# Eight cores, two transformer layers: score products by batch with the mask set once, inputs and every engine's order rearranged

## The chip, the cores and the metric

The kernel runs on one Trainium2 chip, on 8 cores in two dies of four (cores 0 to 3 and 4 to 7). Every core runs the same program on its own 4 of the 32 sequences; the cores exchange nothing. The metric is the device time of the slowest core in microseconds (us). Engines of a core: TensorE (PE; its weight loads are PEld), VectorE (DVE), ScalarE (ACT), GpSimd (POOL) and SyncE (SP), which here only issues DMA transfers. Each engine works through its own instructions in order, and waits on semaphores for the others.

## What is computed

The sizes: 32 sequences of 64 tokens, width 128; a core has 4 sequences, 256 tokens. The reference, cut to what matters:

```python
# x, ctx: (32, 64, 128)
x = x + tanh(g_xattn[0]) * attention(layernorm(x), ctx, ctx)     # 16 heads of 64; 128 learned
                                                                 # memory keys and values beside
                                                                 # the 64 of the own sequence
x = x + tanh(g_ffn[0])   * signed_ffn(layernorm(x))              # 256 -> 512 -> 512 -> 128, +-1 weights
x = x + tanh(g_xattn[1]) * recurrence(layernorm(x), ctx, ctx)    # 64 steps, one after the other
x = x + tanh(g_ffn[1])   * routed_experts(layernorm(x))          # 8 of 32 experts, and a shared one

# attention: scores over the 128 memory keys and the own 64 keys of each sequence
k_ext = concatenate([k_proj, mk]); v_ext = concatenate([v_proj, mv])
attn = softmax(q @ k_ext.T / sqrt(64)); out = attn @ v_ext @ wo

# recurrence, one step
r = decay * r + k_t * v_t
inp = (q_t * r) @ Wi.T + bi
gate = sigmoid(inp @ Wg.T + bg)
state = tanh((gate * state + (1 - gate) * inp) @ A.T + inp @ Bm.T)
out_t = state @ Wo.T + bo
```

## The kernel before

**Tiling.** The 64 positions of each sequence are cut into two halves of 32 (`NH` = 2). A half holds 4 sequences x 32 positions = 128 tokens, one tile of 128 partitions. Attention works on head pairs: `i = 8 * half + j`, with 8 pairs `j` of two heads, so 16 groups of scores. Half 0 goes through attention, the signed network (`T0`, `L1`, `L2`, `L3`), and the inputs of the recurrence (`T1`, `Wi`, `Wg`, `Z`). Then the recurrence starts, while the attention of half 1 ends and the signed network of half 1 is worked on between its steps. Step 32 needs the inputs of half 1. When the first 32 states are there, half 0 goes on to the experts (`ro`, `T2`, `logit`, then for 8 chunks of experts and the shared one `G` gate, `U` up, `Th` transposes, `dn` down) between the steps 32 to 63. Behind the last step the same comes for half 1 alone: that is the tail.

**A step of the recurrence** is a loop over three engines: PE multiplies the 4 gated columns by `half_a` (L907, 128x4), ACT takes tanh (L460), DVE gates the state (L648), and PE again. There are 63 such products behind the first state.

**A group of scores** (`scores`, L806 and L810). The banks `score_banks` hold for one head pair two times 256 columns: 128 of memory keys and 128 of own keys of two sequences (`NP` = 2 pairs of sequences). One product takes the 64 rows of a head, 64 query columns (two sequences of 32) and 256 key columns; there are 4 of them on four 64x64 quarters of the array (2 heads x 2 pairs of sequences). Since two sequences share a product, each query also meets the other sequence's keys. Two further bf16 products of 128 columns (`mask_l`, `mask_r`, L810) add a large number there, for each group again. Then DVE takes the extremes (L554), ACT the exponentials (L429), DVE the inverse sums (L558), POOL scales (L327), PE transposes (L817), DVE copies to `pt` (L563), PE multiplies by the values (L830 and L835), ACT copies to `o_t` (L435), and PE projects (L846).

**Order.** What stands in which place on each engine is set by tables of numbers (`PE_AT`, `ACT_AT`, `DVE_AT`, `POOL_AT`): for each stage a slot for each of its calls; all are sorted by slot and written out. An engine that meets a stage whose inputs aren't there waits, and all behind it in its table with it. Keep-warm products (`warm`, L761) multiply the identity into a bank that no one reads; `WARM_AT` gives bank and number for each such place, 127 products in all.

**Inputs.** SP issues the loads one behind the other: `head`, `front` (the context, the first two 128-column tiles of the key and query weights, and the memory keys of pairs 0 and 1), `wv`, `bv`, `mv`, the last four tiles of the key and query weights (two loads), `wo`, `signs`, `bo0`, `l1_w` and the rest. ACT issues three more at its start: tiles 2 and 3 of key and query weights, and the memory keys of pairs 2 to 7 into `keys`, which is laid out by pair, so that each piece is 512 bytes. POOL copies the memory keys of pairs 0 and 1 from `front` to `keys` (L322). DVE makes the halved recurrence weights `half_a` (L579) from `l1_w` in its slot 18 of the table, in the middle of the attention of half 0.

## Time and profile before

| | us |
|---|---|
| median of 3 runs | 150.43 (150.28 to 150.85) |
| the profiled execution, its own time | 150.05 |
| its span on the slowest core (core 3) | 148.5 |
| spans of the eight cores | 143.7 to 148.5 |

| engine on core 3 | busy us | share of the span | instructions |
|---|---|---|---|
| PE | 134.7 | 91% | 1039 |
| PEld | 108.9 | 73% | 1039 |
| DVE | 75.2 | 51% | 283 |
| ACT | 56.9 | 38% | 208 |
| POOL | 42.8 | 29% | 77 |

The span runs from the first to the last instruction of a core; 1.55 us of the execution lie around it. A row of the timeline gives the start, how long the merged pieces took together, engine, line, the tile written and those read, shapes and the number of pieces; in brackets stands the idle time before it and what ended it. A float32 product is recorded as two passes, so "x8" at L806 are 4 products; a transpose or an identity product is one pass. The ends of PE's pieces are modelled and overlap the next piece: what a piece costs is read from the start of one row to the start of the next.

### The profile page before, as it was taken

Reading aid. Unit: us, or ns where it says so; the run is one execution under the profiler, and the core shown is the slowest. Engines: PE = TensorE matmul, PEld = TensorE weight load, DVE = VectorE, ACT = ScalarE, POOL = GpSimd, SP = SyncE. Lnnn points to the kernel's source line nnn. Section 1 sums busy time; section 2 is a strip of 40 time slices with the busy share of each in tenths; the row PEclk is TensorE's granted clock in tenths of the full one; section 3 lists DMA queues with packets and bytes.
Section 4 is the critical chain, followed back from the end, with each engine's and each line's share of the span. In section 5 each row is a group of like instructions: output and inputs, shape, how many; then the busy total and the mean of one; then the engine's idle time right before and its main releaser. Section 6 shows DMA issues by size and latency. Waiting matters only on the chain.

```text
span 148.5 us, 3045 instructions; the slowest of 8 cores (143.7 to 148.5 us)
## 1 busy us (share of the span) xinstructions
PE 134.7 (91%) x1039; PEld 108.9 (73%) x1039; DVE 75.2 (51%) x283; ACT 56.9 (38%) x208; POOL 42.8 (29%) x77
## 2 busy tenths in 40 slices
PE   5699896999999979899899989998999898998993
PEld 5563554568659646788789979877898797987892
DVE  2546665784272796743431163468824310559720
ACT  2014492759251626633231312253754111035640
POOL 1230497696034336430100020100822000101830
PEclk9999999999999999999999996899999855579888
DMA  4999768940000000000000000000000000000000
GB/s 107 265 365 345 203 143 276 316 181 7 0 4 0 0 2 4 0 0 0 4 0 4 0 2 0 0 0 2 4 0 0 18 4 0 0 0 2 0 4 18
DMA packets 3903, 8.47 MB, mean 57 GB/s; under 512 B 496, under 2 KB 2352, under 8 KB 3504
## 3 DMA queue, kind: packets, MB, share of 16 engines
q1 hardware_dynamic: 2816, 7.62, 16.6%
q10 hardware_dynamic: 1072, 0.66, 1.6%
q8 instruction: 9, 0.15, 0.4%
q14 instruction: 6, 0.05, 0.1%
HBM read 8.14 MB, written 0.13 MB: 56 GB/s over the span
## 4 chain that ended last, share of the span: by engine, by line
PE 68%; DMA 10%; DVE 9%; ACT 4%; SPq 4%; issue 2%; POOL 0%; DVEq 0%; ACTq 0%; POOLq 0%
DMA l_w<-in_l_w 10%; PE score_banks L761 6%; PE bank L972 6%; PE score_banks L907 5%; PE bank L761 5%; PE bank L907 4%; PE bank L817 4%; PE bank L830 3%; PE score_banks L806 3%; PE bank L846 3%; PE score_banks L874 3%; PE bank L874 3%; PE score_banks L932 2%; PE score_banks L942 2%; PE bank L835 2%
## 5 line engine op out<-in xcount | busy, mean ns | idle before, releaser
L648 DVE SCALAR_TENSOR_TENSOR gated<-gate_th,state 128x4 f32<-128x4 f32 x63 | 11.5, 182 | 31.6 <-ACT state L460 31.2
L327 POOL TENSOR_TENSOR prob<-prob,inv_sum 128x256 f32<-128x256 f32 x32 | 19.3, 624 | 22.0 <-DVE inv_sum L558 21.8
L318 POOL TENSOR_TENSOR rstd<-mean_var,minus_half 128x1 f32<-128x1 f32 (+1 forms) x7 | 4.0, 573 | 49.2 <-DVE mean_var L503 49.2
L429 ACT ACTIVATE prob<-score_banks,row_min 128x256 f32<-128x256 f32 x32 | 14.9, 471 | 6.8 <-PE bank L817 6.1
L761 PE MATMUL bank<-ident 128*128 128x128 f32 x83 | 15.5, 321 | 1.8 <-POOL ident L312 1.8
L388 POOL TENSOR_TENSOR hid<-gu,chosen 128x256 f32<-128x256 f32 x16 | 9.6, 614 | 23.8 <-DVE chosen L694 18.9
L907 PEld LDWEIGHTS score_banks<-gated,half_a 128*128 128x128 f32 x64 | 11.7, 223 | 4.5 <-DVE gated L648 3.8
L563 DVE COPY pt<-bank 128x512 f32<-128x512 f32 x16 | 11.0, 687 | 7.7 <-PE bank L817 6.9
L761 PEld LDWEIGHTS bank<-ident 128*128 128x128 f32 x83 | 12.9, 181 | 2.1 <-issue 2.0
L907 PE MATMUL score_banks<-gated,half_a 128*128 128x4 f32 x64 | 11.9, 256 | 1.5 <-DVE gated L648 1.4
L460 ACT ACTIVATE state<-score_banks 128x4 f32<-128x4 f32 x32 | 5.7, 177 | 19.2 <-PE score_banks L907 19.1
L907 PE MATMUL bank<-gated,half_a 128*128 128x4 f32 x62 | 10.9, 246 | 1.5 <-DVE gated L648 1.3
L554 DVE TENSOR_REDUCE row_min<-score_banks 128x2 f32<-128x512 f32 x16 | 10.9, 684 | 2.4 <-PE score_banks L810 2.0
L907 PEld LDWEIGHTS bank<-gated,half_a 128*128 128x128 f32 x62 | 9.2, 188 | 3.5 <-DVE gated L648 2.6
L460 ACT ACTIVATE state<-bank 128x4 f32<-128x4 f32 x32 | 5.7, 177 | 15.5 <-PE bank L907 15.1
L806 PE MATMUL score_banks<-keys,q_t 64*64 64x256 f32 x128 | 10.6, 401 | 0.4 <-ACT prob L429 0.4
L761 PE MATMUL score_banks<-ident 128*128 128x128 f32 x44 | 10.7, 397 | 0.0
L817 PE MATMUL bank<-ident,prob 128*128 128x128 f32 x64 | 10.1, 280 | 0.3 <-DVE pt L563 0.3
L972 PE MATMUL bank<-expert,h_t 128*128 128x128 f32 x64 | 10.2, 299 | 0.0
L761 PEld LDWEIGHTS score_banks<-ident 128*128 128x128 f32 x44 | 8.9, 231 | 0.1
L972 PEld LDWEIGHTS bank<-expert,h_t 128*128 128x128 f32 x64 | 8.8, 208 | 0.1
L817 PEld LDWEIGHTS bank<-ident,prob 128*128 128x128 f32 x64 | 7.3, 144 | 1.2 <-POOL prob L327 0.4
(173 smaller groups left out, 252.2 us busy)
## 6 DMA issues: line engine op xcount, KB each, us to landing
expert<-in_gate_w SPq DMA_DIRECT2D x1, 1024.0 KB, 19.2
expert<-in_up_w SPq DMA_DIRECT2D x1, 1024.0 KB, 21.3
expert<-in_down_w SPq DMA_DIRECT2D x1, 1024.0 KB, 22.1
front<-in_front SPq DMA_DIRECT2D x1, 512.0 KB, 5.7
wv<-in_wv SPq DMA_DIRECT2D x1, 512.0 KB, 7.0
bv_bc<-in_bv SPq DMA_DIRECT2D x1, 512.0 KB, 8.0
mv<-in_mv SPq DMA_DIRECT2D x1, 512.0 KB, 9.0
wo<-in_wo SPq DMA_DIRECT2D x1, 512.0 KB, 11.6
```

The costliest lines, as they stand in the source:

```text
L327: nc.gpsimd.tensor_tensor(pb, pb, inv_sum[:, i % 2, q:q + 1].to_broadcast([P, 2 * P]), ALU.mult).wait_op(s_inv, i + 1, GE).then_inc(s_pn, 1)
L388: nc.gpsimd.tensor_tensor(hid[:, k % RING, :].rearrange("p (e i) -> p e i", i=I), gu[:, k % RING, :].rearrange("p (e i) -> p e i", i=I), c ...
L429: nc.scalar.activation(prob[:, i % 2, q, :], B_S[i % 2][:, q, 0:2 * P], ACT.Exp, bias=row_min[:, i % 2, q:q + 1], scale=-1.0, accum_out=ro ...
L460: nc.scalar.activation(of_step(state[:, h, :], t), of_step(B_Z[h][:, 0:TH], t), ACT.Tanh).wait_op(s_z, t + 1, GE).then_inc(s_st, 1)
L554: nc.vector.tensor_reduce(row_min[:, i % 2, :], B_S[i % 2][:, :, 0:2 * P], AX.X, ALU.min).wait_op(s_s, i + 1, GE).then_inc(s_mx, 1)
L563: nc.vector.tensor_copy(pt[:, i % 2].rearrange("p q n c -> p (q n c)"), B_T[:]).wait_op(s_t, i + 1, GE).then_inc(s_pt, 1)
L648: nc.vector.scalar_tensor_tensor(out=gated[:, t % 2, :], in0=of_step(gate_th[:, n // SH, :], n), scalar=1.0, in1=of_step(state[:, t // SH, ...
L761: nc.tensor.transpose(idle[:, 0:P], ident[:], ident[:])
L806: nc.tensor.matmul(B_S[i % 2][rows, e, 0:2 * P], q_t[hs, j, h, 2 * q:2 * q + 2].rearrange("p b s -> p (b s)"), keys[hs, j, 0:2 + q:1 + q, ...
L817: mm = nc.tensor.transpose(B_T[:, P * (2 * q + n):P * (2 * q + n) + P], prob[:, i % 2, q, P * n:P * n + P], ident[:]).wait_op(s_pn, NP * i ...
L907: nc.tensor.matmul(of_step(B_Z[t // SH][:, 0:TH], t), half_a[:, 0, :], gated[:, (t - 1) % 2, :], start=False, stop=True, skip_group_check= ...
L972: mm = nc.tensor.matmul(B_DN[:, 0:D], h_t[:, k % RING, P * i:P * i + P], expert[:, 2, P * m:P * m + P], start=m == 0, stop=False).wait_op( ...
```

## The change

- The group of scores is cut by sequence: 8 products of 64 rows x 32 query columns by 128 memory keys (L811 after), then 8 of 64 x 32 by the 64 keys of the own sequence (L815 after). No product meets a foreign key. The masked places are written once, ahead of all groups, by a new stage `mask` (2 products in each of two places), and no group writes there again.
- `keys` is laid out with the pairs inside, and the memory keys come by DMA straight to it: pairs 0 and 1 as the third load, pairs 2 to 7 as the seventh, both from SP. POOL's copy is gone, and so are ACT's three loads. Tiles 2 and 3 of key and query weights are one load (`wkq1`), tiles 4 to 7 another (`wkq2`); `front` is 384 KB, was 512.
- The tables of all four engines are new. There are 17 keep-warm places, were 42, with 74 products, were 127.
- The step's product could now be cut in two for steps named in `IN_TILES`; the tuple is empty, so every step is one product as before.
- ACT's first copy (`xt0`) and the wait for `head` are now stages of the table.

```diff
 WARM_AT = (before: 42 pairs; after:)
+WARM_AT = ((1, 24), (3, 2), (3, 4), (3, 3), (3, 4), (3, 4), (3, 4), (3, 4), (3, 4), (3, 4), (3, 3), (3, 2), (3, 1), (3, 1), (3, 3), (3,
+           4), (3, 3))
+IN_TILES = ()
...
-        keys = sb("keys", [P, HP, 1 + NP, P])
+        keys = sb("keys", [P, 1 + NP, HP, P])
...
                 sp.dma_start(front[:].rearrange("p n c -> p (n c)"), a["front"]).then_inc(s_front, 16)
+                sp.dma_start(keys[:, 0, 0:2, :], a["mk_t"][:, 0:2, :]).then_inc(s_mk0, 16)
+                sp.dma_start(wkq1[:], a["wkq1"]).then_inc(s_w1, 16)
                 sp.dma_start(wv[:], a["wv"]).then_inc(s_wv, 16)
                 sp.dma_start(bv_bc[:], a["bv"].partition_broadcast(P)).then_inc(s_bv, 16)
+                sp.dma_start(keys[:, 0, 2:HP, :], a["mk_t"][:, 2:HP, :]).then_inc(s_mk, 16)
                 sp.dma_start(mv[:], a["mv"]).then_inc(s_mv, 16)
-                sp.dma_start(w_rest[:, 1, CUTS[1]], a["wk"][:, CUTS[1]]).then_inc(s_wk[1], 16)
-                sp.dma_start(w_rest[:, 0, CUTS[1]], a["wq"][:, CUTS[1]]).then_inc(s_wq[1], 16)
+                sp.dma_start(wkq2[:], a["wkq2"]).then_inc(s_w2, 16)
...
-                nc.gpsimd.tensor_copy(keys[:, 0:2, 0, :], mk_front.rearrange("p (j k) -> p j k", k=MEM)).wait_op(s_front, 16, GE).then_inc(s_mk0, 1)
...
-                act.dma_start(w_rest[:, 1, CUTS[0]], a["wk"][:, CUTS[0]]).then_inc(s_wk[0], 16)
-                act.dma_start(w_rest[:, 0, CUTS[0]], a["wq"][:, CUTS[0]]).then_inc(s_wq[0], 16)
-                act.dma_start(keys[:, 2:HP, 0, :], a["mk_t"]).then_inc(s_mk, 16)
...
+                def mask(n):
+
+                    pe.wait_ge(s_mask, 2 + B + 2)
+                    for e in range(2):
+                        nc.tensor.matmul(B_S[n][:, e, P:2 * P], mask_l[:], mask_r[:], start=True, stop=True)
+
...
-                    for q in range(NP):
+                    for b in range(B):
                         for e in range(2):
-                            hs, rows = slice(DK * e, DK * e + DK), slice(2 * SH * q, 2 * SH * q + 2 * SH)
-                            nc.tensor.matmul(B_S[i % 2][rows, e, 0:2 * P],
-                                             q_t[hs, j, h, 2 * q:2 * q + 2].rearrange("p b s -> p (b s)"),
-                                             keys[hs, j, 0:2 + q:1 + q, :], start=True, stop=False)
-                    for e in range(2):
-                        mm = nc.tensor.matmul(B_S[i % 2][:, e, P:2 * P], mask_l[:], mask_r[:], start=False, stop=True)
+                            hs, rows = slice(DK * e, DK * e + DK), slice(SH * b, SH * b + SH)
+                            nc.tensor.matmul(B_S[i % 2][rows, e, 0:P], q_t[hs, j, h, b], keys[hs, 0, j, :], start=True, stop=True)
+                    for b in range(B):
+                        for e in range(2):
+                            hs, rows, of = slice(DK * e, DK * e + DK), slice(SH * b, SH * b + SH), slice(S * (b % 2), S * (b % 2) + S)
+                            mm = nc.tensor.matmul(B_S[i % 2][rows, e, P + of.start:P + of.stop], q_t[hs, j, h, b],
+                                                  keys[hs, 1 + b // 2, j, of], start=True, stop=True)
                     mm.then_inc(s_s, 1)
```

What the tables move is told by the orders. **PE, from the first transposes to the second group of scores.** L755 (L757 after) are the values, `xt` products are queries, `front` with `w_rest` or `wkq` are keys. Before:

```order
L761 MATMUL bank<-ident 128x128
L769 MATMUL bank<-front,w_rest 128x256
L767 MATMUL bank<-xt,front 128x256
L755 MATMUL bank<-wv,front 128x512
L806 MATMUL score_banks<-keys,q_t 64x256 x4
L810 MATMUL score_banks<-mask_r,mask_l 128x128 x2
L767 MATMUL bank<-xt,front 128x256
L755 MATMUL bank<-wv,front 128x512
L806 MATMUL score_banks<-keys,q_t 64x256 x4
L810 MATMUL score_banks<-mask_r,mask_l 128x128 x2
```

and after:

```order
L757 MATMUL bank<-wv,front 128x512
L768 MATMUL bank<-xt,front 128x256
L770 MATMUL bank<-front,wkq 128x256
L811 MATMUL score_banks<-keys,q_t 32x128 x8
L815 MATMUL score_banks<-keys,q_t 32x64 x8
L811 MATMUL score_banks<-keys,q_t 32x128 x8
L815 MATMUL score_banks<-keys,q_t 32x64 x8
L757 MATMUL bank<-wv,front 128x512
L770 MATMUL bank<-xt,wkq 128x256
```

The second group of scores now follows the first at once, and the mask products aren't in the groups.

**PE, from the gate product of half 0 (L894 before, L900 after) to the first step (L907 before, L916 after).** L817 (L823) are transposes of probabilities, L830 and L835 (L836 and L841) the values by probabilities, L846 (L852) the projection, L900 and L901 (L906 and L907) the products `Z`. Before:

```order
L894 MATMUL bank<-inp,l_w 128x128
L806 MATMUL score_banks<-keys,q_t 64x256 x4
L810 MATMUL score_banks<-mask_r,mask_l 128x128 x2
L830 MATMUL bank<-pt,mv 64x128 x2
L835 MATMUL bank<-pt,v_own 64x64 x4
L817 MATMUL bank<-ident,prob 128x128 x4
L806 MATMUL score_banks<-keys,q_t 64x256 x4
L810 MATMUL score_banks<-mask_r,mask_l 128x128 x2
L900 MATMUL bank<-inp,l_w 128x128
L901 MATMUL bank<-drive,half_a 128x128
L817 MATMUL bank<-ident,prob 128x128 x4
L846 MATMUL bank<-wo,o_t 128x128
```

and after:

```order
L900 MATMUL bank<-inp,l_w 128x128
L823 MATMUL bank<-ident,prob 128x128 x4
L836 MATMUL bank<-pt,mv 64x128 x2
L841 MATMUL bank<-pt,v_own 64x64 x4
L906 MATMUL bank<-inp,l_w 128x128
L907 MATMUL bank<-drive,half_a 128x128
L836 MATMUL bank<-pt,mv 64x128 x2
L841 MATMUL bank<-pt,v_own 64x64 x4
L916 MATMUL bank<-gated,half_a 128x4
```

Both groups of scores have left the stretch; all 16 groups now stand ahead of the transpose `T1`.

**PE, at the end of the recurrence.** L972 (L982 after) are the down products of the experts and L953 (L963) the transposes of `hid`. Before, these rows stand around the last steps:

```order
L761 MATMUL score_banks<-ident 128x128 x4
L907 MATMUL score_banks<-gated,half_a 128x4 x2
L761 MATMUL score_banks<-ident 128x128 x3
L907 MATMUL score_banks<-gated,half_a 128x4
L915 MATMUL score_banks<-l_w,state 128x128
L761 MATMUL score_banks<-ident 128x128 x10
L853 MATMUL score_banks<-ident,x_n 128x128
L761 MATMUL score_banks<-ident 128x128 x6
L920 MATMUL score_banks<-route,x_f 128x32
```

and after:

```order
L982 MATMUL bank<-expert,h_t 128x128 x2
L916 MATMUL score_banks<-gated,half_a 128x4
L963 MATMUL score_banks<-ident,hid 128x128 x2
L916 MATMUL score_banks<-gated,half_a 128x4 x2
L925 MATMUL score_banks<-l_w,state 128x128
L982 MATMUL bank<-expert,h_t 128x128 x4
L859 MATMUL score_banks<-ident,x_n 128x128
L982 MATMUL bank<-expert,h_t 128x128 x2
L930 MATMUL score_banks<-route,x_f 128x32
```

The identity products there are gone, and down products of half 0 stand behind the last step.

## Rows read from the trace of the kernel before

**Rows 1.** Spans of cores: span and mean granted TensorE clock

```profile
core 3: 148.5 us, clock 0.927
core 7: 143.7 us, clock 0.988
```

**Rows 2.** Timeline of PE, core 3: start us, us, pieces, [idle before]; value products

```profile
32.56 0.44 PE L830 MATMUL bank<-pt,mv 128*64 128x128 f32 x4
32.83 0.40 PE L835 MATMUL bank<-pt,v_own 128*64 128x64 f32 x8
33.16 0.66 PE L817 MATMUL bank<-ident,prob 128*128 128x128 f32 x4
```

**Rows 3.** The same timeline, two groups of scores one behind the other

```profile
40.29 0.66 PE L806 MATMUL score_banks<-keys,q_t 64*64 64x256 f32 x8
...
41.10 0.66 PE L806 MATMUL score_banks<-keys,q_t 64*64 64x256 f32 x8
41.70 0.28 PE L810 MATMUL score_banks<-mask_r,mask_l 128*128 128x128 bf16 x2
41.82 0.31 PE L853 MATMUL bank<-ident,x_n 128*128 128x128 f32 x1
```

**Rows 4.** Timelines of PE in the attention of half 0: a wait on core 3

```profile
23.93 0.67 PE L769 MATMUL bank<-front,w_rest 128*128 128x256 f32 x2 [1.32 <-DVE keys L550]
```

**Rows 5.** The same on core 0, a wait for the memory keys

```profile
18.76 0.66 PE L806 MATMUL score_banks<-keys,q_t 64*64 64x256 f32 x8 [1.46 <-DMA keys<-in_mk_t]
```

**Rows 6.** Chain that ended last, core 3: start us, us, what; around the first wait

```profile
6.83 15.51 DMA l_w<-in_l_w
22.37 0.36 DVE half_a L579 x2
```

**Rows 7.** Timeline of PE, core 3: from `Wg` of half 0 to the first step

```profile
56.56 0.39 PE L894 MATMUL bank<-inp,l_w 128*128 128x128 f32 x2
...
59.66 0.44 PE L900 MATMUL bank<-inp,l_w 128*128 128x128 f32 x2
...
60.82 0.36 PE L907 MATMUL bank<-gated,half_a 128*128 128x4 f32 x2
```

**Rows 8.** Timeline of PE, core 3: a step with one up product behind it

```profile
98.43 0.39 PE L907 MATMUL score_banks<-gated,half_a 128*128 128x4 f32 x2
98.67 0.68 PE L942 MATMUL bank<-expert,x_f 128*128 128x256 f32 x2
99.28 0.38 PE L907 MATMUL score_banks<-gated,half_a 128*128 128x4 f32 x2
```

**Rows 9.** Timeline of PE, core 3: ten identity products ahead of `T0` of half 1

```profile
72.45 0.39 PE L907 MATMUL bank<-gated,half_a 128*128 128x4 f32 x2
72.70 1.29 PE L761 MATMUL bank<-ident 128*128 128x128 f32 x10
73.92 0.33 PE L853 MATMUL score_banks<-ident,x_n 128*128 128x128 f32 x1
```

**Rows 10.** Groups of DVE with shapes apart: busy us, mean ns | idle before

```profile
L648 DVE SCALAR_TENSOR_TENSOR gated<-gate_th,state 128x4 f32<-128x4 f32 x63 | 11.5, 182 | 31.6 <-ACT state L460 31.2
L707 DVE TENSOR_TENSOR gu<-silu,bank 128x256 f32<-128x256 f32 x8 | 3.4, 421 | 0.3
```

**Rows 11.** Timeline of PE, core 7: first step, last step, `ro`, first gate product of half 1

```profile
62.08 0.36 PE L907 MATMUL bank<-gated,half_a 128*128 128x4 f32 x2
...
122.74 0.39 PE L907 MATMUL score_banks<-gated,half_a 128*128 128x4 f32 x2
123.39 0.77 PE L915 MATMUL score_banks<-l_w,state 128*128 128x128 f32 x2 [0.27 <-ACT state L460]
...
127.38 0.68 PE L932 MATMUL score_banks<-expert,x_f 128*128 128x256 f32 x2
```

**Rows 12.** Timeline of PE, core 3: ten identity products behind `ro`, then `T2`

```profile
126.11 2.34 PE L761 MATMUL score_banks<-ident 128*128 128x128 f32 x10
128.24 0.42 PE L853 MATMUL score_banks<-ident,x_n 128*128 128x128 f32 x1
```

More of the change, by code:

```diff
@@ L102 @@
[L102 to L108 removed]
+    mask=(2, 5), keys=(1, 4, 9, 15, 19, 23, 26, 31), tr_x=(3,), queries=(6, 8, 13, 16, 18, 22, 27, 37), values=(7, 12, 14, 17),
@@ new lines @@
+    scores=(10, 11, 20, 24, 29, 33, 36, 42, 45, 50, 58, 60, 65, 76, 82, 83), tr_p=(21, 25, 30, 34, 39, 43, 48, 51, 59, 66, 75,
+    79, 86, 90, 98, 104), out=(28, 32, 35, 41, 44, 49, 52, 55, 62, 81, 84, 91, 93, 100, 102, 110), proj=(38, 40, 46, 47, 53, 54,
+    56, 57, 80, 88, 95, 96, 106, 107, 108, 112), T0=(61, 117), L1=(63, 64, 120, 122), L2=(67, 68, 69, 70, 71, 72, 73, 74, 126,
+    128, 130, 132, 136, 138, 140, 142), L3=(77, 78, 146, 147), T1=(85, 155), Wi=(87, 158), Wg=(89, 162), Z=(92, 167), step=(94,
@@ L135, in build @@
         cols = head[:, NH * D:NH * D + NCOLS]
-        front = sb("front", [P, 4, FRONT])
-        ctx_t, wk_front, wq_front, mk_front = (front[:, n, :] for n in range(4))
+        front = sb("front", [P, 3, FRONT])
+        ctx_t, wk_front, wq_front = (front[:, n, :] for n in range(3))
         ident = sb("ident", [P, P])
@@ L170, in build @@
         carried = sb("carried", [P, T])
-        w_rest = sb("w_rest", [P, 2, HD - FRONT])
+        wkq1 = sb("wkq1", [P, 2, FRONT])
+        wkq2 = sb("wkq2", [P, 2, REST])
         wv = sb("wv", [P, HD])
@@ L489, in _ @@
                 }
-                nc.scalar.activation(xt0[:], B_T[:, 0:T], ACT.Copy, scale=-0.5).wait_op(s_tr, 1, GE).then_inc(s_xnt, 1)
                 run(stages, ACT_AT)
@@ L906, in step @@
                     t = n + 1
-                    nc.tensor.matmul(of_step(B_Z[t // SH][:, 0:TH], t), half_a[:, 0, :], gated[:, (t - 1) % 2, :], start=False, stop=True,
-                                     skip_group_check=True).wait_op(s_gs, t, GE).then_inc(s_z, 1)
+                    parts = 2 if n in IN_TILES else 1
+                    for c in range(parts):
+                        cs = slice(P // parts * c, P // parts * c + P // parts)
+                        mm = nc.tensor.matmul(of_step(B_Z[t // SH][cs, 0:TH], t), half_a[:, 0, cs], gated[:, (t - 1) % 2, :], start=False,
+                                              stop=True, skip_group_check=True).wait_op(s_gs, t, GE)
+                    mm.then_inc(s_z, 1)
                 def recurrence_out(h):
@@ L976, in _ @@
                 stages = {
-                    "warm": warm, "keys": project_keys, "tr_x": transpose_first, "queries": project_queries, "values": values, "scores": scores,
+                    "warm": warm, "keys": project_keys, "tr_x": transpose_first, "queries": project_queries, "values": values, "mask": mask, "scores": scores,
                     "tr_p": transpose_probs, "out": outputs, "proj": output_projection,
@@ L1041 @@
         "in_head": lay(np.concatenate([xs[c], cols, np.zeros((P, HEAD - NH * D - NCOLS), cols.dtype)], axis=1)),
-        "in_front": lay(np.concatenate([cs[c].T, wk[:, :FRONT], wq[:, :FRONT], mk_t[:, :2].reshape(P, -1)], axis=1))} for c in range(NCORES)]
+        "in_front": lay(np.concatenate([cs[c].T, wk[:, :FRONT], wq[:, :FRONT]], axis=1))} for c in range(NCORES)]
     nc = build_program()
```

96 lines of the change are left out of this document (44 added, 52 removed).

## The prediction

> **What bounds the kernel now.** I read the spans of the cores first, then PE's timeline from start to end on the slowest core and on the fastest, then the chain of waits around PE's few idle stretches, then DVE's groups. All cores run one program, yet their spans lie 4.8 us apart, and the ends go with the granted clock: 143.7 us at 0.988 against 148.5 us at 0.927 [rows 1]. The program falls into three parts. *Front*, up to the first step of the recurrence at 60.8 us on core 3 [rows 7]: PE goes from piece to piece, and its waits are few. *Recurrence*: 63 small products, each waiting for DVE, which waits for ACT, which waits for PE. With one product of 256 columns behind it a step takes 0.85 us (98.43 to 99.28) [rows 8]; I take that as the floor, set by the loop and not by PE's load. On core 7 the 62 gaps take 60.66 us (62.08 to 122.74) [rows 11], against 62 x 0.85 = 52.7 at the floor: 8.0 us are more than the loop needs. *Tail*: from `ro` (123.39) on, PE, DVE and POOL share the experts of half 1 alone; it lasts 143.7 - 123.4 = 20.3 us on core 7. So a microsecond of PE work is worth one in the front, little between two steps if the gap stays under 0.85, and one in the tail.
>
> **Score groups.** Before, a group costs 0.81 us where another cut of the array follows (40.29 to 41.10) and 0.72 where a full product follows (41.10 to 41.82); most are followed by value products, so I take 0.77. Of it 0.60 are the 4 products up to the mask's first pass (41.10 to 41.70) [rows 3]. Those 4 products are 8 passes of 256 columns; they lie side by side on the four quarters, since 0.60 for two rounds leaves 0.30 for a round. The changed group has two rounds of 128 columns and two of 64 on eight tiles, if eight lie side by side as four do: 192 columns where there were 256, so 0.60 x 192 / 256 = 0.45, and no mask. Lower bound 0.45. Upper bound: nothing in this trace is cut to 32 columns, and the nearest rows are the value products, 8 passes of 64 columns in 0.33 us (32.83 to 33.16) [rows 2], 0.041 us each; 32 passes at that pace are 1.31 us. I take 0.50: the 64x64 row is the same kind of work with the same two row halves, and the value products have two tiles, not eight, to overlap. 16 groups x (0.77 - 0.50) = **-4.3 us**, all of it ahead of the first step.
>
> The Trainium skill ("TensorE: Matmul & The Clock Gate", section "Measured speedup vs the span model") says that products on different tiles overlap, with about 4 ns more for each tile, up to 16 tiles. The trace agrees as far as four tiles [rows 3]; by that rule the group would stay near the 0.45 of the lower bound.
>
> **Other PE work in the front.** The mask is written in two places, 0.12 us each by the second mask row (41.70 to 41.82) [rows 3]: +0.25. Thirteen value groups instead of eleven stand ahead of the first step, each 0.27 + 0.33 = 0.60 (32.56 to 33.16) [rows 2]: +1.2. Two identity products fewer at 0.12 (ten in 1.22) [rows 9]: -0.25. Sum with the scores: **-3.1 us**.
>
> **Loads.** On core 3 PE stood 1.32 us for `keys` of DVE [rows 4]. DVE stood in front of `half_a`, which waits for `l1_w`, landed at 22.3 us [rows 6]; behind it were the copy to `pt` and that key tile. The new table puts `half_a` behind the whole attention of half 0, just ahead of the first step: **-1.3 us**. On core 0 it is another wait, 1.46 us for the memory keys of pairs 2 to 7 [rows 5], issued last of ACT's three in pieces of 512 bytes. They are now seventh on SP in pieces of 3 KB, behind 2.0 MB, ahead of `mv` and `wkq2`, and they are needed at the third group. A core had one of the two waits or the other, so this saving is not summed twice. What can be late next is `wkq2`, needed ahead of the third group, and the last bytes of 3.4 MB. Nothing in the rows prices it but the waits of the same kind: 0 to 1.5 us. POOL's copy and ACT's three issues go at no gain, since no PE piece waited for them.
>
> **From `Wg` to the first step.** 59.66 - 56.56 = 3.1 us pass between `Wg` and `Z` [rows 7], with two score groups, a value group and a transpose group in between, while the gate needs only one ACT and one DVE piece. Both score groups are now ahead; the work is shifted, not removed, so I count it in the PE work above and not again. It makes the front less exposed to one late piece: if PE idles 0.5 to 1 us where the normalisations of the signed network are awaited, the idle places are the same as before. For new ones I give back 0.2. Front: -3.1 - 1.3 + 0.2 = **-4.2 us**, the first step at 56.6 on core 3.
>
> **Recurrence.** Between first and last step the order loses two value groups (1.2 us), 35 identity products (85 to 50, 4.2 at 0.12), six down products, one shared down product and one transpose (1.6 at 0.22 for a two-pass product, by 0.12 for a pass). That is 7.0 us of PE work, but most of it lay under the floor. The visible cases are like that of rows 9: a gap with ten identity products puts the next piece 1.47 us behind the step. Against this, DVE has what it had: eight gaps hold two pieces of 421 ns [rows 10] and the gating of 182, 1.02 us, 0.17 over the floor each; the normalisations and the choice of experts put four or five small pieces in a gap six times, which I take at the 1.47 of rows 9 less 0.85, 0.6 each, at most; two gaps with 0.88 of PE work, 0.25 over each. Remaining excess 1.4 + 3.6 + 0.5 = 5.5, and some 1.0 for the last transposes of half 1's attention, against 8.0 now: **-1.5 us**. Bounds: 0 if DVE holds every long gap, -4 if the small pieces fit under the floor. The undivided step is what it was: 0.
>
> **Tail.** Behind `ro` 16 identity products (1.9 us) give way to six down products (6 x 0.24 = 1.4), under the same wait for the normalisation; a transpose and the shared down product of half 0 (0.35) now stand among the products of half 1. **0**, within 0.5.
>
> **Sum.** 150.05 - 4.2 - 1.5 = 144.35 for the profiled execution (its span and 1.55 us around it). The median of the runs is 0.38 above it, so **144.7 us**.
>
> **Rivals.**
>
> *Narrow passes don't overlap eightfold.* Each pass has a price of its own. At the pace of the value rows, 0.041 us [rows 2], a group costs 1.31, 16 x 0.81 = 13 us more than I count: 157.7 us. It decides the sign from 0.50 + 5.7 / 16 = 0.86 us a group, 27 ns a pass. For it: twice as many instructions per group as in any row, and no row with 32 columns. Against it: the 64x64 passes overlap fully. Chance 0.10. A milder form at 25 ns, 0.80 us a group, gives 144.7 + 4.8 = 149.5, about no change; chance 0.06.
>
> The same page of the skill (section "Wait — 56ns, not 53.3ns?") puts the floor from one start to the next at about 25 ns however few the columns; by that rule it would be this milder form. No row here has passes so short that they could show it.
>
> *The clock.* The keep-warm products go from 127 to 74, and there are none behind the step where half 1's expert work hasn't begun: steps there have one pair of transposes or nothing behind them. Ten identity products took 1.22 us at the full level, 2.4 GHz [rows 9], and 2.13 us behind `ro` on core 3 [rows 12], near the lower one, 1.2 GHz, after a stretch with only steps and 4 such products each. From the first step to the end core 3 takes 148.5 - 60.8 = 87.7 us and core 7 143.7 - 62.1 = 81.6 [rows 1, 7, 11]: the clock is worth up to 6 us. The slowest core has this already; if every core falls to the lower level sooner and longer, half as much again is lost, 147.7. Chance 0.15.
>
> *The front isn't PE's.* If exponentials and scaling set the pace, faster scores only make PE wait. Then the loads' 1.3 and the recurrence's 1.5 are left: 147.6. For it: PE's slack shrinks by a tenth. Against it: in the attention of half 0 the only waits over 0.4 us are those of rows 4 and 5. Chance 0.15.
>
> *A load is late* (`wkq2`): +1.5, 146.2. Chance 0.04.
>
> **Numbers.** Forecast 144.7 with chance 0.50, its own range 142.5 to 146.5 (groups at 0.45 to 0.60, recurrence 0 to -4). Eight in ten: below lies little, above I go to the milder form of the first rival and leave out its full form: **142.0 to 149.5**. 0.5% is 0.75 us, about what a measurement of this kernel can tell from no change. Faster: 0.50 + 0.15 + 0.15 + 0.04, less a little for their upper ends, 0.81; same 0.07; slower 0.12.
>
> **What would show it.** A group of scores (first L811 to the next line) at 0.45 to 0.55 us; above 0.86 the first rival holds. No wait over 0.5 us for loads on PE between 8 and 40 us. First step at 56 to 58 us on all cores. Last less first step about 59 us on a core with full clock. From `ro` to the end 20 to 21 us at full clock. If the first step comes at 59 or later with groups of 0.5, the front isn't PE's; if clocks are under 0.93 on most cores, it is the clock. It would be wrong if gains in the front come back as waits at the norms of the signed network, or if DVE holds more gaps than I count.

## The result and the profile after

| | before | after |
|---|---|---|
| median of the runs, us | 150.47 (4 runs, 150.28 to 150.85) | 146.57 (4 runs, 145.76 to 146.91) |
| the profiled execution | 150.05 | 146.91 |
| spans of the eight cores | 143.7 to 148.5 | 141.5 to 145.3 |
| first step, mean of the cores | 61.85 | 62.20 |
| first step to last step | 62.31 | 59.18 |
| last step to the end | 22.35 | 21.68 |

The ratio after to before is 0.974, with a 95% interval of 0.969 to 0.979. Some executions of every kernel are slower, with the cores of one die at a lower granted clock, and the ratios in this text leave those out. The forecast was 144.7 with a range of 142.0 to 149.5. The sign is right and the time lies in the range, but the parts of the sum came out otherwise: the front, which was to give 4.2 us, gives nothing (61.85 to 62.20); the recurrence gives 3.1 where 1.5 was expected, and the tail 0.7 where nothing was.

PE's timeline of the changed kernel, core 2, says why the front gives nothing. Columns as before.

```profile
17.70 0.45 PE L811 MATMUL score_banks<-keys,q_t 64*32 64x128 f32 x16
17.94 0.32 PE L815 MATMUL score_banks<-keys,q_t 64*32 64x64 f32 x16
18.19 0.66 PE L823 MATMUL bank<-ident,prob 128*128 128x128 f32 x4
...
25.97 0.42 PE L811 MATMUL score_banks<-keys,q_t 64*32 64x128 f32 x7
31.65 0.44 PE L811 MATMUL score_banks<-keys,q_t 64*32 64x128 f32 x5 [5.26 <-issue]
...
32.45 1.22 PE L770 MATMUL bank<-xt,wkq 128*128 128x256 f32 x2
...
64.41 0.39 PE L916 MATMUL bank<-gated,half_a 128*128 128x4 f32 x2 [0.28 <-DVE gated L650]
```

A group takes 18.19 - 17.70 = 0.49 us, which is the 0.50 of the forecast against the 0.81 and 0.72 of [rows 3]. But in the seventh group PE stops for 5.26 us between two products of one line, and the profile names nothing that it waits for ("issue"). Every core has this stop at the same product, of 1.84 to 5.26 us (core 0 a second one of 0.71), 3.1 us on average. Behind it the granted clock is at its lower level for a while on seven cores; core 1, whose stop of 1.84 us is the shortest, stays at 1.00. The windows of core 2 (from:to, us, busy time of each engine with instructions, granted clock, DMA share, GB/s):

```profile
26.40:31.60 5.20, 0.00 (x0) 0.00 (x0) 0.43 (x2) 0.49 (x3) 3.10 (x4) 0.91 0.92 295
31.60:38.00 6.40, 6.35 (x85) 5.30 (x87) 2.19 (x4) 1.76 (x6) 1.19 (x2) 0.54 0.47 196
38.00:44.00 6.00, 6.00 (x130) 4.99 (x130) 3.51 (x8) 4.79 (x17) 2.97 (x6) 1.00 0.01 3
```

PE stands while the DMA engines are 92% busy with the expert loads, and then works at 0.54 of the clock, near the lower level of 1.2 GHz: the pair at 32.45 takes 1.0 us to the next piece, where such a pair takes 0.4 to 0.5 at 1.00. The DMA queues of core 2, packets, MB and share of the 16 engines, first from 18.5 to 29 us, then from 29 to 31.6:

```profile
q1 hardware_dynamic: 850, 1.58, 73.3%
q14 instruction: 1, 0.01, 0.2%
...
q1 hardware_dynamic: 115, 0.85, 90.5%
q8 instruction: 1, 0.02, 2.7%
```

Between 18.5 and 29 us the queue q8 "instruction" moves nothing, then one packet (its record in the trace starts at 29.07 and has 16 KB), and PE goes on at 31.65. On every core the stop ends 2.2 to 3.1 us after such a packet began.

### The profile page after: what moved, and what is told of

Its sections match the earlier page's. It is cut to its first block, busy times and chain, and to the rows that moved or that the text cites. A ratio compares the mean times of both kernels' runs of the same rounds, so it can differ in the third digit from the quotient of the medians.

```text
span 145.3 us, 3651 instructions; the slowest of 8 cores (141.5 to 145.3 us)
## 1 busy us (share of the span) xinstructions
PE 127.8 (88%) x1342; PEld 103.6 (71%) x1342; DVE 75.0 (52%) x283; ACT 56.9 (39%) x208; POOL 42.3 (29%) x76
## 4 chain that ended last, share of the span: by engine, by line
PE 75%; DVE 9%; issue 6%; DMA 5%; ACT 2%; SPq 1%; DVEq 0%; ACTq 0%
PE bank L982 7%; PE score_banks L916 7%; PE bank L916 6%; PE bank L823 6%; DMA wv<-in_wv 5%; PE bank L770 4%; PE bank L836 4%; PE score_banks L811 4%; PE bank L852 3%; PE score_banks L880 3%; PE bank L763 3%; PE bank L952 3%; PE bank L757 3%; PE bank L942 3%; PE bank L880 2%
## 5 line engine op out<-in xcount | busy, mean ns | idle before, releaser
L650 DVE SCALAR_TENSOR_TENSOR gated<-gate_th,state 128x4 f32<-128x4 f32 x63 | 11.1, 176 | 31.1 <-ACT state L463 30.9
L916 PEld LDWEIGHTS score_banks<-gated,half_a 128*128 128x128 f32 x64 | 11.2, 217 | 9.8 <-DVE gated L650 9.5
L916 PE MATMUL score_banks<-gated,half_a 128*128 128x4 f32 x64 | 12.9, 272 | 3.1 <-DVE gated L650 2.9
L763 PE MATMUL bank<-ident 128*128 128x128 f32 x74 | 13.7, 324 | 1.8 <-POOL ident L316 1.8
L916 PEld LDWEIGHTS bank<-gated,half_a 128*128 128x128 f32 x62 | 9.2, 188 | 5.8 <-DVE gated L650 4.5
L463 ACT ACTIVATE state<-bank 128x4 f32<-128x4 f32 x32 | 5.7, 178 | 19.0 <-PE bank L916 18.5
L916 PE MATMUL bank<-gated,half_a 128*128 128x4 f32 x62 | 11.6, 258 | 1.7 <-DVE gated L650 1.7
L811 PE MATMUL score_banks<-keys,q_t 64*32 64x128 f32 x256 | 8.1, 294 | 5.3 <-issue 5.3
L763 PEld LDWEIGHTS bank<-ident 128*128 128x128 f32 x74 | 11.4, 181 | 1.7 <-issue 1.7
L982 PE MATMUL bank<-expert,h_t 128*128 128x128 f32 x64 | 12.5, 338 | 0.0
L982 PEld LDWEIGHTS bank<-expert,h_t 128*128 128x128 f32 x64 | 11.0, 245 | 0.1
L823 PE MATMUL bank<-ident,prob 128*128 128x128 f32 x64 | 10.7, 293 | 0.0
L811 PEld LDWEIGHTS score_banks<-keys,q_t 64*32 64x32 f32 x256 | 3.3, 108 | 7.7 <-issue 6.9
L420 ACT ACTIVATE q_t<-bank,neg_q 128x256 f32<-128x256 f32 x8 | 3.8, 475 | 11.6 <-PE bank L770 9.1
L823 PEld LDWEIGHTS bank<-ident,prob 128*128 128x128 f32 x64 | 7.7, 152 | 0.8 <-POOL prob L330 0.2
```

The costliest lines, as they stand in the source:

```text
L463: nc.scalar.activation(of_step(state[:, h, :], t), of_step(B_Z[h][:, 0:TH], t), ACT.Tanh).wait_op(s_z, t + 1, GE).then_inc(s_st, 1)
L650: nc.vector.scalar_tensor_tensor(out=gated[:, t % 2, :], in0=of_step(gate_th[:, n // SH, :], n), scalar=1.0, in1=of_step(state[:, t // SH, ...
L763: nc.tensor.transpose(idle[:, 0:P], ident[:], ident[:])
L811: nc.tensor.matmul(B_S[i % 2][rows, e, 0:P], q_t[hs, j, h, b], keys[hs, 0, j, :], start=True, stop=True)
L823: mm = nc.tensor.transpose(B_T[:, P * (2 * q + n):P * (2 * q + n) + P], prob[:, i % 2, q, P * n:P * n + P], ident[:]).wait_op(s_pn, NP * i ...
L916: mm = nc.tensor.matmul(of_step(B_Z[t // SH][cs, 0:TH], t), half_a[:, 0, cs], gated[:, (t - 1) % 2, :], start=False, stop=True, skip_group ...
```

## Experiments

TensorE's records are counted below in order of start (weight loads, products and its own semaphore instructions), the record at which PE goes on after a stop named "issue". In the changed kernel it is 699 on all cores.

**e1_experts_late.** The changed kernel, its expert loads later.

```diff
                 sp.dma_start(route_w[:], a["route_w"]).then_inc(s_wr, 16)
+                sp.wait_ge(s_st, 1)
                 for n, w in enumerate(("gate_w", "up_w", "down_w")):
```

> The changed kernel with one wait more on SP: the three expert loads of 1 MB each (gate_w, up_w, down_w) are issued only when the first state of the recurrence is there, not at the start. In the changed kernel PE stands still on every core in the seventh group of scores, for 1.84 to 5.26 us, with nothing that it waits for (issue), at the same instruction (5 of L811 behind 7), while the DMA engines are full of the expert loads. Theory A (code is late): PE's next block of instructions comes by DMA in a packet of 16 KB and stands in line behind the loads. Then with the expert loads gone from that stretch the standstill goes or shrinks under 0.5 us on every core, the first step comes at 57.5 to 59 us instead of 60.5 to 64.4, and the kernel takes 143.0 to 144.5 us, 2 to 3.5 less than the changed one (146.6). The loads are needed only near 90 us, so they cost nothing. Theory B (the form): narrow products themselves, or a wait at that place, make PE stand. Then the standstill stays at 2 to 5 us at the same place and the time stays at 146.6.

Measured 141.08 us (139.69 to 142.88), 0.936 of before (0.927 to 0.945), 5.5 us less than the changed kernel. The first step comes at 55.84 to 57.35 on all cores, mean 56.53; the forecast for core 3 had been 56.6. The seventh group on core 2 is whole, and the next piece follows at once:

```profile
25.89 0.45 PE L812 MATMUL score_banks<-keys,q_t 64*32 64x128 f32 x16
26.14 0.32 PE L816 MATMUL score_banks<-keys,q_t 64*32 64x64 f32 x16
26.39 0.70 PE L771 MATMUL bank<-xt,wkq 128*128 128x256 f32 x2
```

Theory A holds. The gain is larger than I gave it: the first step is 5.7 us earlier for a stop of 3.1. From the first group of scores to the first step a core of the changed kernel takes 5.6 us longer on average (50.0 for 44.4); 3.3 of it is idle time of PE, and 2.2 are pieces that take longer, in a stretch where the clock is at its lower level for 4.4 us on average. (Core 1, without a slow stretch, still loses 0.9 in its pieces, which stays open.)

The packets' own times show why the block was late. In the changed kernel the packet ahead of the stop begins 5.1 to 8.4 us after PE passed record 443, one block earlier; here it begins 1.3 to 2.7 us after it. With narrow groups PE needs 5.4 us for these 256 records, so a packet that begins 5.1 us late is too late, and one that begins 2.7 us late is not. The kernel before had late packets too, 6.2 to 10.0 us after record 187 (one block before 443), but with wide groups it needs 12.2 us or more for these 256 records, and never stood still.

**e4_experts_at_group_7.** The same line, but `sp.wait_ge(s_s, 7)`: the loads start where the stop was.

> The changed kernel with the same three expert loads issued by SP when the seventh group of scores is there, near 26 us. Theory A (code is late): the standstill in the seventh group goes, since nothing stands in line there any more, and the next blocks of PE's code, fetched between 26 and 40 us, are late instead: a standstill of 0.5 to 3 us at another place, some 250 recorded instructions further (near 32 to 36 us), perhaps one more behind it; the time lies between the kernel with the loads held back to the recurrence and the changed one, 144.5 to 146.5. Theory B (the form): the standstill stays in the seventh group, 2 to 5 us, and nothing new comes; 146.6.

Measured 145.54 us (144.26 to 154.01), 0.966 of before (0.955 to 0.977). The stop leaves the seventh group and ends 8.5 to 11.4 us later on all eight cores, with 2.27 to 3.95 us. Core 0:

```profile
36.69 0.30 PE L816 MATMUL score_banks<-keys,q_t 64*32 64x64 f32 x13
39.27 0.30 PE L816 MATMUL score_banks<-keys,q_t 64*32 64x64 f32 x3 [2.27 <-issue]
```

It moved 512 records, from 699 to 1211, not the 250 that I expected; the block at 955 came in time, perhaps since it was asked for before the loads filled the engines (its packet begins at 26.8 to 29.6 us). The place is tied to the loads, and not to the product.

**e2_wide_groups.** The changed kernel with the groups of before (4 wide products, two mask products):

```diff
-                    for b in range(B):
-                        for e in range(2):
...
+                    for q in range(NP):
+                        for e in range(2):
+                            hs, rows = slice(DK * e, DK * e + DK), slice(2 * SH * q, 2 * SH * q + 2 * SH)
+                            nc.tensor.matmul(B_S[i % 2][rows, e, 0:2 * P],
+                                             q_t[hs, j, h, 2 * q:2 * q + 2].rearrange("p b s -> p (b s)"),
+                                             keys[hs, 0:2 + q:1 + q, j, :], start=True, stop=False)
+                    for e in range(2):
+                        mm = nc.tensor.matmul(B_S[i % 2][:, e, P:2 * P], mask_l[:], mask_r[:], start=False, stop=True)
```

> The changed kernel, order and loads as they are, with the groups of scores of before: 4 products of 64 query columns by 256 key columns and two mask products in each group (the mask stage stays and is overwritten). It is the score change alone, undone. A group costs 0.77 again by the rows of before, against 0.50 in the changed kernel: 16 x 0.27 = 4.3 us more PE work in front of the first step. Theory A (code is late): a group has 20 recorded instructions instead of 64, PE reaches the same number of instructions some 10 us later, when the loads are done, and the standstill of 1.84 to 5.26 us goes; first step at 61 to 62.5 us on all cores, the time 146.5 to 148.5: the narrow form's gain was nearly eaten by the standstill. Theory B (order or loads make PE stand, not the number of instructions): the standstill stays, first step at 64 to 67, 150 to 151.

Measured 146.08 us (144.01 to 146.59), 0.965 of before (0.951 to 0.978); that and the changed kernel's 0.974 can't be told apart. By theory A I had expected the stop to go, and it did not: four cores (0, 2, 5, 6) have one of 1.51 to 3.43 us, at record 443, from some 28 to 32 us on. Core 5:

```profile
28.17 0.28 PE L815 MATMUL score_banks<-mask_r,mask_l 128*128 128x128 bf16 x2
31.88 0.92 PE L770 MATMUL bank<-xt,wkq 128*128 128x256 f32 x2 [3.43 <-issue]
```

The new order with wide groups comes to an earlier block limit while the loads run; here the packet begins 9.5 to 11.1 us after record 187 on these four cores and 4.0 to 6.8 on the others. 443 + 256 = 699, and 699 + 512 = 1211; core 0's second stop in the changed kernel is at 955 = 699 + 256. So the stops stand on a grid of 256 records.

**e3_before_narrow.** The kernel before, its order and loads, with the narrow groups alone:

```diff
                         pe.wait_ge(s_mask, 2 + B + 2)
+                        for n in range(4):
+                            nc.tensor.matmul(B_S[n // 2][:, n % 2, P:2 * P], mask_l[:], mask_r[:], start=True, stop=True)
...
-                    for q in range(NP):
...
+                    for b in range(B):
+                        for e in range(2):
+                            hs, rows = slice(DK * e, DK * e + DK), slice(SH * b, SH * b + SH)
+                            nc.tensor.matmul(B_S[i % 2][rows, e, 0:P], q_t[hs, j, h, b], keys[hs, j, 0, :], start=True, stop=True)
...
```

> The kernel before, with its order and its loads, and only the groups of scores changed to the narrow form, with the mask set once ahead of the first group. It is the score change alone. Without a standstill 16 x 0.27 = 4.3 us less would make 146.1. Theory A (code is late): PE reaches the same number of instructions near 26 us here too, while the expert loads run, and stands still for 2 to 4 us within one group of scores; first step at 59.5 to 62, time 147.5 to 150. Theory B (the new order or loads make PE stand): no such standstill, first step at 57 us, time 146.0 to 146.5.

Measured 154.59 us (152.93 to 156.45), where before took 150.17: the narrow form alone makes this kernel slower, and more than theory A had said (147.5 to 150). The record gives no interval for this difference. The trace shows the reason: all eight cores stop at record 443, near 24 us, for 0.92 to 8.05 us, and the first step comes at 63.1 to 71.7. Core 6:

```profile
32.08 0.46 PE L808 MATMUL score_banks<-keys,q_t 64*32 64x128 f32 x7 [8.05 <-issue]
```

**e5_wide_late, e6_before_narrow_late, e7_before_late.** These close the square: wide groups in the new order, narrow groups in the old one, and the kernel before as it was, each with the wait of the first experiment ahead of the expert loads and no other edit.

> The changed kernel with the wide groups of scores of before (4 products by 256 key columns and two mask products in each group) and with the three expert loads held back until the first state. Beside the kernel with narrow groups and the same late loads (141.1 us, first step at 55.8 to 57.4) it prices the score change without the standstill. Theory A1 (the front is PE's, the score term was right): 16 x 0.27 = 4.3 us more in front of the first step, which comes at 60.2 to 61.7; time 144.5 to 146.0; no standstill over 0.5 us with issue as its reason. Theory A2 (DVE, ACT and POOL set the pace of the front in part): narrow groups bring less than they save on PE, the first step comes at 57 to 59.5 and the time is 142 to 144.

> The kernel before, its order as it was, with narrow groups and the mask set once, and the three expert loads held back until the first state. With early loads it stood still for 0.9 to 8 us at its recorded PE instruction 443, and took 154.6. Theory A (code is late) says the standstill goes. What is left then tells what the narrow groups are worth in the old order: if PE sets the pace, 16 x 0.27 = 4.3 us less than before, first step at 57 to 58 and 146 us; if the other engines do (with early loads PE's wait for DVE ahead of T1 grew from 0.95 to 1.53 us, where four groups had become shorter), 0.5 to 2.5 us less, first step at 59 to 61 and 148 to 149.5. I take the second. Theory B (narrow products make PE stand): 150 or more.

> The kernel before with nothing changed but the three expert loads held back until the first state. No core of it stands still for its code, since it reaches the recorded PE instructions 443 and 699 later. Theory A (code is late): the late loads change nothing or next to nothing, 149.5 to 150.5; perhaps the waits of 1.3 to 1.8 us for keys and memory keys stay as they are, since those loads stand ahead of the expert loads in the same queue. Theory C (late loads help by themselves, through less traffic for everything else): 147 to 149, and the gain seen with narrow groups is then not the standstill alone.

| order and loads | groups | expert loads | us | first step, mean | stops named issue |
|---|---|---|---|---|---|
| before | wide | at the start | 149.9 to 150.5 | 61.85 | none |
| before | narrow | at the start | 154.6 | 66.92 | 8 cores, 0.92 to 8.05 |
| before | wide | late | 150.3 | 61.99 | none |
| before | narrow | late | 150.2 | 62.12 | 4 cores, 0.61 to 1.95 |
| after | wide | at the start | 146.1 | 61.99 | 4 cores, 1.51 to 3.43 |
| after | narrow | at the start | 146.6 | 62.20 | 8 cores, 1.84 to 5.26 |
| after | wide | late | 142.9 | 58.15 | none |
| after | narrow | late | 141.1 | 56.53 | none |

The kernel before gains nothing visible in its front from late loads (theory A; its ratio, 0.990 from 0.981 to 0.999, is too near 1 to build on). In the old order with narrow groups and late expert loads I had expected no stop, but four cores keep one at record 443. PE comes to it near 23 us, when the other loads end; why the packet is late there, with the DMA engines only 0.3 to 0.7 busy on cores 0 and 7 from 20 to 24 us, no run shows.

The worth of the narrow form is read on cores without a stop or a load wait, from the first group of scores to the first step: 46.96 us before, 46.70 in the new order with wide groups, 44.39 with narrow ones. So it is 2.3 us on the path. PE itself saves more: the group falls from 0.742 to 0.498 us on average (11.88 against 7.97 us for 16), 3.9 us; but PE's idle time there grows from 1.38 to 2.45 us, and the pieces beside the groups take 0.5 us more, most of it in the transposes of probabilities (7.38 for 6.99). In the old order such cores (4 and 6) show 46.68 and 46.45, a gain of 0.3 and 0.5, and their idle time is 4.03 and 4.85 where it was 2.14. The rows of core 0 of the kernel before with narrow groups and late loads:

```profile
24.99 0.34 PE L809 MATMUL score_banks<-keys,q_t 64*32 64x128 f32 x7 [1.78 <-issue]
...
54.91 0.33 PE L857 MATMUL bank<-ident,x_n 128*128 128x128 f32 x1 [1.52 <-DVE x_n L521]
```

The wait ahead of `T1` was 0.95 with wide groups, on every core of the kernel before: DVE's chain sets the time there.

**e8_values_in_halves.** The first experiment, with the value weights in two loads.

```diff
+                sp.dma_start(wv[:, 0:HD // 2], a["wv"][:, 0:HD // 2]).then_inc(s_wv, 16)
                 sp.dma_start(keys[:, 0, 0:2, :], a["mk_t"][:, 0:2, :]).then_inc(s_mk0, 16)
                 sp.dma_start(wkq1[:], a["wkq1"]).then_inc(s_w1, 16)
-                sp.dma_start(wv[:], a["wv"]).then_inc(s_wv, 16)
+                sp.dma_start(wv[:, HD // 2:HD], a["wv"][:, HD // 2:HD]).then_inc(s_wv2, 16)
```

> The changed kernel with late expert loads (141.1 us) and the load of the value weights cut in two of 256 KB, the first half moved up to stand right behind the context, ahead of the memory keys and wkq1, the second where the whole was. In the changed kernel and in the one with late loads PE waits 0.4 to 2.4 us for these weights on five or six of eight cores, at its first value product near 9 us. If that wait delays the first step, the wait shrinks under 0.5 us on most cores and the first step comes 0.7 to 1.3 us earlier, 139.8 to 140.6; if another load (wkq1, memory keys, value bias) is late in its place, the wait moves to the next product and nothing is gained, 141.

Inconclusive in time (139.46 to 156.01 in four executions, no ratio). In the trace the waits for `wv` are gone, but core 3 waits 1.95 us for `wkq1` and cores 4 and 5 wait 0.6 and 0.54 for `wkq2`; the first step is at 56.6 on average, as without the edit. The wait moved; nothing was gained.

**e12_experts_late_again, e10_half_a_early, e11_no_warm, e9_fill_at_end.** The first experiment again and three kernels that differ from it in one thing: `half_a` early, no keep-warm products but the first 24, and 36 identity products more, behind the last seven steps and `ro`. In this order:

```diff
-    ... scales=(1,), out_gate=(5,), half_a=(62,), ...
+    ... scales=(1,), out_gate=(5,), half_a=(17.5,), ...
-WARM_AT = ((1, 24), (3, 2), (3, 4), ...
+WARM_AT = ((1, 24),) + 16 * ((3, 0),)
-WARM_AT = (...)
+WARM_AT = (...) + 7 * ((7, 4),) + ((7, 8),)
```

> The changed kernel with the expert loads held back until the first state, run again beside the next three, which each differ from it in one thing. 140 to 142 us as the first time (141.1), first step at 55.8 to 57.4 us on all cores, no standstill with issue as its reason.

> The kernel with late expert loads and half_a moved back on DVE to where the kernel before had it, behind a key tile and ahead of a maximum in the attention of half 0, near 19 us. The weights it waits for (l1_w) land at 21 to 23 us. If the loads term of my sum (1.3 us on a core that has this wait) was right, DVE stands 1 to 3 us there, PE waits for keys right after, and the first step comes 0.5 to 1.5 us later on most cores; time +0.5 to +1.5. If l1_w is there in time, since the expert loads no longer run beside it, nothing changes.

> The kernel with late expert loads and without the 50 keep-warm products between first and 32nd step (the 24 at the start stay). The rival on the clock in my prediction said that fewer of them cost up to 3 us in a kernel that went from 103 to 50 there. If so, taking the other 50 away lowers the granted clock between 57 and 90 us, the steps there grow over 0.85 us and the time rises by 1 to 3 us. Else, since the pieces between steps lie under the 0.85 us of the loop, first to last step stays at 59 us and the time within 0.5 us.

> The kernel with late expert loads, and more work for TensorE's clock: 4 identity products behind each of the last seven steps and 8 behind ro, which no one reads. In the kernel without them the granted clock is 0.50 (the lower level, 1.2 GHz) from 120 to 125 us on core 6, around ro, after steps with one or two pieces behind them, and from ro to the end 20.0 to 22.1 us pass. Theory of the clock: with the fill the clock stays at its upper level there, ro to the end takes 19.0 to 20.3 us on all cores, and the kernel 0.5 to 1.5 us less than the one without. Rival: the pieces at the lower level lie beside waits for DVE's norms and the choice of experts, so nothing is gained, and the last steps become 0.1 us longer each where the fill holds PE: 0 to +0.8 us.

*Again*: 140.75 us (138.57 to 141.27), 0.933 of before (0.912 to 0.955); first step at 56.1 to 57.1. It repeats.

*half_a early*: 142.19 us (141.06 to 143.19). DVE waits for `l1_w` on six cores, 0.65 to 1.97 us:

```profile
22.00 0.36 DVE L582 TENSOR_SCALAR half_a<-l_w 128x128 f32<-128x128 f32 x2 [1.97 <-DMA l_w<-in_l_w]
```

This is core 7, and there the stretch from first scores to first step is 46.03 us against 44.39. On the other cores with the wait it is 44.7 to 46.0: 0.3 to 1.6 us, where the forecast had 1.3 for a core that has it.

*No warm*: 151.8 us (150.2 to 159.3), 11 us more where I had expected 1 to 3 at most, 1.009 of before (1.003 to 1.015). PEclk of its page of the profile, in tenths of the full clock, in 40 slices:

```profile
PEclk9999999999999999995555555555999977658999
```

From some 67 us on, for 10 slices of 3.7 us, the clock is at its lower level, and first to last step takes 68.7 to 70.5 us, not 59.1. The steps no longer hold 0.85: with two products of the signed network (four passes) behind them they take 1.28 us, as PE's timeline of core 0 shows:

```profile
72.55 0.43 PE L916 MATMUL bank<-gated,half_a 128*128 128x4 f32 x2
72.83 1.20 PE L880 MATMUL score_banks<-act_t,ffn_w 128*128 128x128 f32 x4
73.83 0.43 PE L916 MATMUL bank<-gated,half_a 128*128 128x4 f32 x2
```

*Fill at the end*: 141.72 us (140.77 to 143.54), no better than without. `ro` to the end takes 19.7 us on all cores where it was 20.1 to 22.1, but first to last step is 59.2 to 62.1, on average 60.7 where the two runs without the fill have 59.1 and 59.4. Both theories held at once, and cancel.

## Why the prediction came out as it did

**Score groups (-4.3).** The cost of a group was right (0.49 for the expected 0.50; the eight tiles overlap, so neither form of the first rival came). 0.49 us for 32 passes is 15 ns a pass, so the floor of about 25 ns that the prediction quotes for its milder form does not hold for passes on different tiles. The step that failed is "16 groups x (0.77 - 0.50) = -4.3 us, all of it ahead of the first step": PE saves 3.9, but only 2.3 reach the path, as PE's idle time grows by 1.1 us and its other pieces by 0.5. The share of the rival "the front isn't PE's" was real, and in the old order it took most of the gain. Against this rival the prediction had put that waits over 0.4 us stood only in rows 4 and 5. It overlooked the 0.95 ahead of `T1` on all eight cores, and 0.91 for ACT's `prob` on core 7.

**What I left out.** A group went from 20 recorded weight loads and products to 64. I priced the passes and not their number as code. The stop of 1.84 to 5.26 us, and the slow stretch behind it, cost the front 5.7 us on average, all that it had gained. Late code explains it: the late loads remove the stop (twice, and with wide groups too), loads at the seventh group move it, and narrow groups in the old order bring it on; it stands on a grid of 256 TensorE records, only while the DMA engines are full of loads or just after, and the packet of the instruction queue begins 2.2 to 3.1 us before PE goes on. Two forecasts from it failed, the stops at record 443 with wide groups in the new order and with late loads in the old one: it tells where a stop can be, but I could not say beforehand which packet would be late. What was not tried is to give the code's packets another path. The prediction's own sign would have misled: it took a first step at 59 or later with groups of 0.5 as proof that other engines set the pace, and here more than half of the loss was PE waiting for its code.

The Trainium skill ("Runtime: NRT & Kernel Launch", section "Instruction fetch mechanics") says that an engine's instructions are fetched in blocks of 16 KiB, 256 of them, by a DMA queue of its own while it works on, and that crossing a block is mostly hidden. The grid of 256 and the packet of 0.02 MB agree. Hidden it is with the DMA engines free, as in the first experiment, or with 12 us of work in a block, as in the kernel before; with 5.4 us of work and the DMA engines full it cost 1.84 to 5.26 us.

**Other PE work, loads (+1.2, -1.3).** With late loads the first step comes 5.3 us earlier than before: the first group starts 1.3 us earlier (12.10 for 13.43 on average), 1.5 are waits for keys and memory keys that are gone (48.43 to 46.96), 0.3 the order (to 46.70) and 2.3 the narrow groups (to 44.39). The +1.2 for value groups is there as PE work (7.9 for 6.7 us), but the new order also took 0.8 us off PE's idle time and 0.5 off the wide groups themselves (11.9 for 12.5), so that the order as a whole gave 0.3. The waits' 1.5 are near the forecast 1.3. That the first group also starts earlier I had not counted; the smaller `front` may be the reason, which no run tests. "A core had one of the two waits or the other" was a misreading: core 4 had both (1.28 and 1.79 us), and cores 1, 5 and 6 had neither. `half_a` early again cost 0.3 to 1.6 us on the cores with the wait, so that part of the term holds. "No wait over 0.5 us for loads on PE" was wrong: four cores of the changed kernel wait 0.93 to 2.36 us for `wv`, and core 1 another 1.62 for `wkq2`. Such a wait for `wkq2` was a rival of mine; it hit one core.

**Recurrence (-1.5).** I took core 7, whose clock held, and counted excess over 0.85. The sum fits there, 60.66 to 59.12, but by luck: its first 55 gaps fell by 3.8 us (54.70 to 50.95), near the bound of -4, and the last seven grew by 2.2 (5.96 to 8.17), with down products behind the steps and the clock at its lower level. How much of the 2.2 is the clock's is not shown. And six of the other cores took 61.9 to 63.9 before, since their clock fell once or twice on the way, and after the change all take 59.0 to 59.6. Windows of core 3 before and of core 2 after, around the attention's end (90 to 96 us):

```profile
90.00:96.00 6.00, 5.91 (x35) 5.49 (x35) 2.86 (x15) 1.16 (x6) 0.55 (x1) 0.72 0.00 0
```

```profile
90.00:96.00 6.00, 5.54 (x43) 4.44 (x42) 2.75 (x15) 1.80 (x8) 0.65 (x2) 1.00 0.00 0
```

The term was mis-sized because the metric is the slowest core and I counted on the fastest.

**Tail (0).** `ro` to the end fell from 21.65 to 20.85 on average. The mean clock in it rose from 0.83 to 0.88: from 134 to 143 us six cores ran at 0.81 to 0.86 before, and all run at 0.92 to 1.00 after.

**The clock rival** came out mixed. The mechanism is real, 11 us when the fill is gone. In the first 50 gaps no core of the changed kernel leaves the upper level, where six cores of the kernel before fell to the lower one once. But in the last steps and around `ro` all cores now stand at the lower level. Between first and last step the clock is low for 7.8 us on average, where it was 4.7, and the mean clock there is 0.93 for 0.96. It fell where it costs less. Whether the places of the 50 products or the new order of the other work held the middle, no run separates.

**Sum.** Forecast -5.7 us, measured -3.9: front +0.35 for -4.2, recurrence -3.1 for -1.5, tail -0.7 for 0, by the means of the cores. On the slowest cores, which the metric takes (3 before, 2 after), it is +3.6, -4.8 and -2.1. The time came near by luck: the front's miss and the recurrence's had opposite signs.

## What to carry to other kernels

Count a change's instructions as well as its passes: where a stage is cut into smaller products while large loads are under way, look at which record PE comes to a new block of code, and hold back the loads that are needed late (here one wait on SP, 141.1 for 146.6 us, the best kernel of this study). A saving on PE is worth on the path only what the other engines' chain leaves of it, and both it and the clock are to be read on the slowest core. Keep-warm products are judged by the clock that they hold, not by their number.

## What the runs showed that I had not expected

- PE can stand for 0.6 to 8.1 us with nothing to wait for but its own code, at places 256 of its records apart, while loads fill the DMA engines (92% on core 2) or just after. In the new order, with the expert loads held back, the same blocks come with no stop.
- With such a stop the clock falls to the lower level for some microseconds (0.54 from 31.6 to 38 us on core 2), and the loss grows well beyond the stop: 3.1 us of stop, 5.7 us later.
- 50 one-pass identity products between the steps, some 6 us of PE time at 0.12 each, are worth 11 us in this order.
- The last seven steps of the changed kernel take 8.2 us where they took 6.0 at full clock. The fill that was tried there did not give this back.
